# Choosing between VectorE and GpSimd for splitting a pair's maxima, by the planner's clocks

## The diff under test

`cut` gets a second condition. In the unmasked layers the step becomes `max_cut1`, on VectorE, where the plan's clock of Pool is more than 1.0 us beyond both the plan's end of the pair's last maximum and the plan's clock of VectorE. Otherwise it stays `max_cut`, on Pool. The wait for the split (`cut_ended`) asks which of the two was placed for the pair, and VectorE's branch now allows for the first two pairs, which have no send before them. All else, the four instructions among it, is as before.

```diff
     def cut():
         L, pr = to_cut.pop(0)
-        t = P.do("max_cut1" if L == 1 else "max_cut", L, pr, bank=max_bank[L, 2 * pr + 1, 7], after=unit_end[L, 2 * pr + 1, 7])
+        t = unit_end[L, 2 * pr + 1, 7]
+        vector = L == 1 or P.at["POOL"] > max(t, P.at["DVE"]) + 1.0
+        t = P.do("max_cut1" if vector else "max_cut", L, pr, bank=max_bank[L, 2 * pr + 1, 7], after=t)
         to_send.append((t, L, pr))
...
             L, pr = n // PAIRS, n % PAIRS
-            if LAYERS[L].causal:
+            if ("max_cut1", L, pr) in step_of:
                 g.wait_ge(nm_parts1, P.nth("max_cut1", L, pr))
             else:
                 g.wait_ge(nm_parts, P.nth("max_cut", L, pr))
...
                     nm, r1, pts = cut_parts(pr)
-                    filled(g, sends[PAIRS * L + pr - 2].banks)
+                    if PAIRS * L + pr >= 2:
+                        filled(g, sends[PAIRS * L + pr - 2].banks)
                     taken(g, [s.more["bank"]])
                     tick(e.tensor_copy(pts[:, :, 0, :], nm))
```

## The program it belongs to

```python
x = x + _L0_attn_ref(_layernorm(x), ...)   # state-space scan
x = x + _L0_ffn_ref(_layernorm(x), ...)    # layer 0: unmasked attention, then experts
x = x + _L1_attn_ref(_layernorm(x), ...)   # layer 1: causal attention with a rotary term
x = x + _L1_ffn_ref(_layernorm(x), ...)    # layer 2: unmasked attention, then experts
```

## Where the time went without the edit

| | |
|---|---|
| median of 3 runs | 2653.51 us (2648.05 to 2658.62) |
| the profiled execution | 2648.0 us, span 2646.2 us |
| PE, DVE, ACT, POOL busy | 2302.0, 1870.3, 1756.0, 841.8 us |
| mean granted clock of TensorE | 0.956 of full speed |
| maxima, DVE L1511 | 1024 of 1218 ns |
| exponentials, ACT L1323 | 2944 of 556 ns |
| share of the chain that ended last, by "DMA RK<-nms" | 1% |

### Its profile

The page is one execution under the profiler, slowest core; times in us unless marked ns, Lnnn a source line. Parts: engine busy times, 40 slices in busy tenths (PEclk is TensorE's granted clock), DMA queues, the critical chain, the costliest instruction groups (busy, mean ns, idle before and its releaser), DMA issues. The chain is left out here.

```text
span 2646.2 us, 43206 instructions
## 1 busy us (share of the span) xinstructions
PE 2302.0 (87%) x15874; PEld 904.1 (34%) x15874; DVE 1870.3 (71%) x3172; ACT 1756.0 (66%) x3663; POOL 841.8 (32%) x1061
## 2 busy tenths in 40 slices
PE   5789989888988998898989999989988998998954
PEld 3222123222322344454445444322123322422424
DVE  5779997988797476457566666688985786697620
ACT  4278877777776665454656656478876876886841
POOL 5350032462264155336505124032022222212124
PEclk8599999999999999898999999999999999999977
DMA  4231104122314422440332122112113312311314
GB/s 163 88 119 48 36 24 123 46 71 78 85 32 127 123 58 70 116 129 17 124 105 69 56 76 69 40 38 71 28 34 109 94 33 83 112 42 54 117 31 172
DMA packets 137880, 205.42 MB, mean 78 GB/s; under 512 B 21130, under 2 KB 104426, under 8 KB 137494
## 3 DMA queue, kind: packets, MB, share of 16 engines
q1 hardware_dynamic: 119238, 141.52, 18.3%
q0 software_dynamic: 17536, 59.58, 7.3%
q10 hardware_dynamic: 896, 1.56, 0.2%
HBM read 138.52 MB, written 60.54 MB: 75 GB/s over the span
## 5 line engine op out<-in xcount | busy, mean ns | idle before, releaser
L1323 ACT ACTIVATE PB<-bank 128x512 f32<-128x512 f32 (+3 forms) x2944 | 1443.5, 556 | 571.0 <-PE bank L1012 293.0
L1511 DVE TENSOR_REDUCE small<-unit 128x1 f32<-128x1024 f32 x1024 | 1213.4, 1218 | 266.1 <-PE unit L1032 252.7
L1032 PE MATMUL unit<-RK 61*128 61x512 bf16 (+4 forms) x2816 | 882.5, 375 | 111.0 <-DVE small L1511 59.6
L1151 PE MATMUL bank<-PB,VP 128*32 128x512 f32 (+3 forms) x5888 | 736.7, 566 | 28.0 <-ACT OS L1331 27.3
L1012 PE MATMUL bank<-RK 64*128 64x512 bf16 x2048 | 675.2, 387 | 79.3 <-ACT PB L1323 31.0
L1508 DVE CUSTOM_DVE_ANT_0 unit<-unit,maskb 128x640 f32<-128x640 f32 (+7 forms) x512 | 384.5, 773 | 271.0 <-PE unit L1032 267.6
L1032 PEld LDWEIGHTS unit<-RK 61*128 61x128 bf16 (+1 forms) x2816 | 202.0, 95 | 489.9 <-DVE small L1511 220.2
L1012 PEld LDWEIGHTS bank<-RK 64*128 64x128 bf16 x2048 | 153.0, 93 | 494.6 <-ACT PB L1323 328.2
L1007 PE MATMUL bank<-RK 128*128 128x256 bf16 (+2 forms) x960 | 276.2, 298 | 5.3 <-ACT PB L1323 2.4
L1008 PE MATMUL bank<-RK 128*128 128x256 bf16 (+2 forms) x960 | 276.6, 297 | 0.0
L1151 PEld LDWEIGHTS bank<-PB,VP 128*32 128x32 f32 x5888 | 139.7, 109 | 263.6 <-issue 215.6
(11 more groups left out here) (197 smaller groups left out, 1871.0 us busy)
## 6 DMA issues: line engine op xcount, KB each, us to landing
RK<-qk_parts SPq DMA_DIRECT2D x128, 192.0 KB
qk_parts<-SC SPq DMA_DIRECT2D x48, 384.0 KB, 2.6
RK<-rqk_parts SPq DMA_DIRECT2D x48, 384.0 KB
qk_parts<-SC SPq DMA_DIRECT2D x48, 256.0 KB, 3.1
RK<-qk_parts SPq DMA_DIRECT2D x128, 96.0 KB
XSB<-x_sorted SPq DMA_DIRECT2D x38, 192.0 KB, 4.1
y_sorted<-XSB SPq DMA_DIRECT2D x38, 192.0 KB, 2.1
qk_parts<-SC SPq DMA_DIRECT2D x48, 128.0 KB, 2.9
```

The lines of the kernel that those rows point to most:

```text
L1032: p = e.matmul(unit[k // 2 - 2][:, c0:c1], slot(L, u, 0, 0, rows)[:, 128 * qt:128 * qt + 128], slot(L, u, 1, 0, rows)[:, c0:c1], start=Tru ...
L1151: p = e.matmul(bank[k][32 * j:32 * j + 32, c0:512], VP[:, 8 * (pr // 8) + kt, 9 * h:9 * h + 32], prob(L, t)[:, c0:512], start=(kt == 0), s ...
L1323: e.activation(prob(L, t)[:, c0:512], bank[k][:, c0:512], ACT.Exp, scale=LAYERS[L].scale).then_inc(bank_free[k], 1)
L1511: e.tensor_reduce(m, unit[k // 2 - 2][:, :], AX.X, ALU.max, negate=True).then_inc(bank_free[k], 1)
```

## A guess before measuring

The time open to the change was taken to be three TensorE stalls in layer 2, 19.0 us. Terms: -7.5 there, -0.7 at pair 27, +4 for VectorE in layer 0, so -4.2 us, to 2649; range 2634 to 2663.

## On the chip

Change in run time: -0.64%.

The changed kernel runs in 2634.39 us (median of 6 runs, 2626.87 to 2640.31) against 2650.78 us for the kernel before: a ratio of 0.9936 with a 95% interval of 0.9912 to 0.996, or 17 us faster (11 to 23). Forecast was 4 us, to 2649, with 2634 as the range's lower end. The direction was right, the size was a quarter.

The account below looks back on a forecast made before the run.

Parts of the forecast that it names:

- three waits for RK<-nms in layer 2: TensorE at pairs 12, 20, 28 waits 19.0 us in all for the split maxima; forecast gain 7.5 us.
- SP's order: On SP the send stands behind two token loads that wait for the scatters, so the earlier split gains only part.
- VectorE's term in layer 0: Six splits moved to VectorE there cost 10.1 us, partly hidden by idle time; 4 us taken, 2.1 to 10.1 bounds.
- a new stall through the altered order: Sign of error: a new stall elsewhere, such as a wait for a fetch, would make every number wrong.
- Rival 2: VectorE held by Pool: nine splits cost 2.05 us each in the open, +18.5 us, 2672; chance 0.10.
- the three of layer 2: Splits of pairs 12, 20, 28, where Pool runs 9.9, 7.4, 7.4 us past the last maximum; taken as sure to move.
- I take no gain here: Half clock behind layer 2's three stalls loses 7.3 us; shorter stalls were not expected to mend it.
- Rival 1: Layer 2's three stalls vanish with their clock falls: -20.6 us, 2633; needs send before token loads or empty DMA queue; chance 0.17.

Follow-up runs that it names:

- engine-alone kernel: Kernel before with its list of steps unchanged; only nine splits (six of layer 0, three of layer 2) run on VectorE: ratio 1.0017, 4.5 us slower.
- layer 0 alone: Kernel before with the new test in layer 0 only, plan made anew; pairs 0, 19 and 26 move to VectorE: ratio 1.0009.
- first held kernel: Kernel before, unmasked splits on Pool; layer 2's sorting block held until the split of pair 12, 20 or 28 is placed: ratio 0.9974, 7 us faster.
- held kernel: Kernel before, unmasked splits on Pool; layer 2's sorting block held until the send of pair 12, 20 or 28 is placed: ratio 0.9917, 22 us faster.

## Afterwards

### Why the prediction was wrong in size

**Right.** What bounds the change: three waits for RK<-nms in layer 2. Where the earlier split is lost: SP's order, with the send behind token loads that wait for the scatters. At pair 12 the forecast was 5.0 us of wait, and the changed kernel has 5.46; at pair 28 it was 3.6 against 2.10, so the gain there is 3.2 and not 1.7. VectorE's term in layer 0 (4 us taken, 2.1 to 10.1 as bounds): the engine-alone kernel costs 4.5 (1.3 to 7.4) for the nine, and layer 0 alone 2.4 (-0.8 to 5.8). That they lie near 4 is partly luck: the forecast priced six moved splits, the planner moved three, and the longer wait at pair 30 stood in no term. The forecast had named a new stall through the altered order as what would make its numbers wrong, and this is one. Rival 2 (VectorE held by Pool) was real as a mechanism: among the engine-alone kernel's nine splits the longest took 2.01 us. But the kernel paid about 0.5 a split, not 2.05. The Trainium skill ("SBUF — State Buffer", section "SBUF: two separate sides") has the pair of ports that VectorE and GpSimd share as a lock held for a whole instruction. The subtraction of 1.26 us, which ends with Pool's multiplication, agrees with that; the splits beside Pool's indirect DMAs took their quiet 0.80 to 0.85.

**The step that failed: "for the three of layer 2 the margin is wide and I take them as sure".** I put the new test to the old plan's clocks, and wrote that the set may change after the first moved step, but costed pair 20 as if the old layout around it stood: 3.6 us gained, 2.9 left. The planner is a feedback. A shorter wait at pair 12 in the plan moves the sorting of the next batch against pair 20 by up to three half steps, so that its split and its send go ahead of the block. That takes the whole 6.51 us and its clock fall. Moving pair 12 alone gives 17.5 us (11.7 to 23.3), as much as the change, and leaves pair 28 as it was (5.18 us of wait).

**The second failed step: "I take no gain here", of the clock.** I kept 7.3 us as the far end. At pair 20 its part came back whole, some 2.8 us (half of 5.7): there was no wait there, and no fall. The stretches of 5.6 us behind pairs 20 and 28 of the changed kernel:

```profile
2209.40:2215.00 5.60, 5.28 (x38) 1.17 (x39) 5.47 (x6) 5.14 (x11) 3.83 (x4) 1.00 0.48 147
2419.60:2425.20 5.60, 5.60 (x30) 2.49 (x31) 2.44 (x2) 3.99 (x7) 0.00 (x0) 0.70 0.01 3
```

Behind pairs 12 and 28 the fall is as long as before, as I had it: 0.51 over 5.6 us behind pair 12, and at pair 28 a mean of 0.70 even after a wait of 2.10 us. From the first main matmul of pair 11 (1972.0, now 1978.0) to that of pair 31 (2526.2, now 2512.9), the changed kernel's profile is 19.3 us shorter. The waits make 11.4 of it (19.0 less 7.6), the clock at pair 20 2.8; the last 5.1 stay open. They are no shorter waits and not less work: TensorE is busy for 486.9 us against 494.7 with the same matmuls, and 2.8 of these 7.8 are the clock. The side work of the experts lies otherwise in the list, but no run separates that. The kernel with pair 12 alone and the first held kernel have such a rest too, 4.0 and 6.5 us by the same sum.

**A wrong reason with a right number.** The forecast said that the send lands when the SP queue's packets in front of it have drained. On another queue it was 1.2 us less late at pair 12 and 0.3 later at pair 20. What fits all runs is that it is late when it is issued into the burst of loads; no run varies that load with the send left where it is. Rival 1's condition, "the send in front of the token loads", was one that I gave 0.17; the planner met it at one pair of three. Its sum for the case that all three waits go, -20.6, holds 6.4 us for VectorE. The kernel with VectorE's splits and no such wait (ScalarE's queue) measured -29, though it also lost the wait at pair 30, and the held kernel, which leaves VectorE alone, -22.

### What to carry to other kernels

A producer that is late is only the first link: follow its result through every in-order queue up to the waiting matmul, and move the item in the queue before moving the work to another engine. A small DMA that somebody waits for should be issued ahead of bulk loads or from a queue that isn't waiting; here the order and the queue were worth 27 us without the engine change, which by itself cost 4.5. Where a planner reacts to its own clocks, cost a change with the plan made anew, since one moved step can pay eight pairs later.

### What was not expected of the hardware

**The clock fell in some profiles and not in others of the same instructions.** At the start of layer 2 the changed kernel and the kernel before have the same list of steps, and yet the profiled executions differ: a mean granted clock of 0.51 against 0.93 over 23 us, with PE busy for 22.3 and 20.9 of them. The table by stretches, first of the changed kernel, then of before:

```profile
1714.00:1737.00 23.00, 22.25 (x95) 6.20 (x94) 12.26 (x12) 8.30 (x22) 0.00 (x0) 0.51 0.05 13
```

```profile
1714.00:1737.00 23.00, 20.90 (x138) 6.58 (x141) 18.43 (x16) 13.12 (x31) 0.66 (x4) 0.93 0.09 23
```

Pair 0's first main matmul is 5.7 us later than before's behind it, where the last split of layer 1 was 0.7 earlier: 6.4 us in one profile, a third of the effect measured. The kernel with the sends of three pairs on ScalarE's queue, whose instructions up to pair 12 are before's, has the half clock too (0.50 over 23.9 us from 1719.2 in its profile). So the fall there isn't the work of the change; what brings it is open. Such falls may be behind the spread of the runs (13 us between the fastest and the slowest of the six); no run shows that. A difference of one pair of profiles has to be read stretch by stretch here.

**A send of 12 KB is late beside bulk loads, on an empty queue too.** Its packets lie within 2.8 us of the issue in a quiet place, and at pair 12, on ScalarE's otherwise empty queue, it takes 5.6 us from the issue to the matmul while 2.2 MB pass on the others within 11.5 us. ScalarE takes 2.13 us of that to issue the two DMAs, where SP takes 1.56.
